# Moving gate multiplications from stage results into weights and expert rows

## What was changed

The gate of an attention is multiplied into its output weights by GpSimd after they have been loaded (for attention 1 also into the output bias row), and `residual` only adds. In the mixture the gate is multiplied into each pair of experts' rows after the bias add, with one more VectorE instruction for each of the 8 pairs, and `combine` waits for it. The mixture's three 128x1024 instructions at the end (divide, gate, add) become one fused multiply and add for each of the 8 tiles. The routed experts' gate stays as it was. The other lines count the semaphores' steps anew.

```diff
--- before.py
+++ after.py
@@ -50,10 +50,11 @@
 
 GATE_STEPS = 3
 CONV_STEPS = 7
-LINK_STEPS = CONV_STEPS + GATE_STEPS + 3
+LINK_STEPS = CONV_STEPS + GATE_STEPS + 2 + NT
 NORM_STEPS = 5
 ROUTE_STEPS = 20
-GP_STEPS = 1 + GROUPS * (NT - 3)
+GP_STEPS = 3 + GROUPS * (NT - 3)
+RES_STEPS = 5
 BATCH_STEPS = LINK_STEPS + ROUTE_STEPS
 TILES1 = NT + E1
 GROUPS1 = TILES1 // 4
@@ -125,6 +126,7 @@
         bv_s = sb("bv_s", [P, 256])
         wo = sb("wo", [P, PAIRS, P])
         bo1 = sb("bo1", [1, P])
+        bo1_gated = sb("bo1_gated", [1, P])
 
 
         QA = [sb(f"QA{i}", [P, T], FR) for i in range(2)]
@@ -844,7 +846,7 @@
                 for t in range(3, NT):
                     values0(i - 1, t)
                 pe.wait_ge(s["p2_exp"], 1 + (h0 + HEADS) * NT)
-                pe.wait_ge(s["wo_in"], (b + 1) * 16)
+                pe.wait_ge(gp_link, b * GP_STEPS + 1)
                 for p in range(3):
                     output_of_pair(p, p == 0, False)
                 for t in range(NT):
@@ -1094,10 +1096,10 @@
                 for p in range(PAIRS):
                     pair(p)
                 last = PAIRS - 1
-                pe.wait_ge(s["wo_in"], (b + 1) * 16)
+                pe.wait_ge(gp_link, b * GP_STEPS + 3)
                 pe.wait_ge(s["p2_exp"], 2 * NT * (n0 + PAIRS))
                 for t in range(NT):
-                    pe.matmul(banks(0, P, t * P), ones_row[:, 0:P], bo1[:, :], start=t % 4 == 0, stop=False,
+                    pe.matmul(banks(0, P, t * P), ones_row[:, 0:P], bo1_gated[:, :], start=t % 4 == 0, stop=False,
                               skip_group_check=True)
                 for t in range(5, NT):
                     output_of_pair(2 * (t - 5), False, False)
@@ -1204,7 +1206,7 @@
 
                 def combine(st):
 
-                    pe.wait_ge(xd_out, 1 + j0 + st + 1)
+                    pe.wait_ge(dv_link, b * BATCH_STEPS + CONV_STEPS + GATE_STEPS + 1 + st + 1)
                     for t in range(NT):
                         mm = pe.matmul(banks(4, P + 1, t * 256), E[:, st, t * P:(t + 1) * P], eo[:, st, :],
                                        start=(st == 0 and t % 2 == 0), stop=(st == NT - 1), skip_group_check=True)
@@ -1261,7 +1263,7 @@
                     elif g == 1:
                         pe.wait_ge(xs_in[1], (b + 1) * 32)
                     if g == 1:
-                        pe.wait_ge(res_link, (b + 1) * 8)
+                        pe.wait_ge(res_link, (b + 1) * RES_STEPS)
                     if g >= 2:
                         pe.wait_ge(xs_T, b * GROUPS1 + g - 1)
                     for i in range(4):
@@ -1722,11 +1724,10 @@
                 dve.tensor_scalar(hT[:, 1:1 + BANK], banks(0, BANK), col[:, scale:scale + 1], col[:, shift:shift + 1],
                                   ALU.mult, ALU.add).then_inc(hT_low, 1)
 
-            def residual(b, k, y, g, gated=xn[:, :, :]):
-
-                step = Chain(dve, res_link, b * 8 + 2 * k)
-                step.done(dve.tensor_tensor(gated, y, g.unsqueeze(1).to_broadcast([P, NT, P]), ALU.mult))
-                step.done(dve.tensor_tensor(x[:, :, :], x[:, :, :], gated, ALU.add))
+            def residual(b, at, y):
+
+                step = Chain(dve, res_link, b * RES_STEPS + at)
+                step.done(dve.tensor_tensor(x[:, :, :], x[:, :, :], y, ALU.add))
 
             def rows_of(b, k):
 
@@ -1928,7 +1929,7 @@
                 dve.tensor_tensor(se_parts[1][:, :], seT[:, :], se_parts[0][:, :], ALU.subtract).then_inc(se_low, 1)
                 dve.wait_ge(s["o_full"], 1 + b + 1)
                 dve.wait_ge(s_xc, 3 * b + 1)
-                residual(b, 0, tiles(banks(0)), rows_of(b, 0))
+                residual(b, 0, tiles(banks(0)))
 
             def attention1(b):
                 s = S[1]
@@ -2075,7 +2076,7 @@
                 for p in range(PAIRS):
                     pair(p)
                 dve.wait_ge(S[1]["o_full"], 1 + b + 1)
-                residual(b, 2, tiles(banks(0)), rows_of(b, 4))
+                residual(b, 2, tiles(banks(0)))
 
             def mixture(b):
                 for i in range(2 * NT):
@@ -2110,6 +2111,8 @@
 
                     dve.wait_ge(xd_full, x0 + 4 * j + 5)
                     dve.tensor_tensor(eo[:, j, 0:P], banks(0, P), bd_rows[:, j, :], ALU.add).then_inc(xd_out, 1)
+                    dve.wait_ge(xd_out, 1 + b * NT + j + 1)
+                    dve.tensor_tensor(eo[:, j, 0:P], eo[:, j, 0:P], rows_of(b, 3), ALU.mult).then_inc(dv_link, 1)
 
                 dve.wait_ge(xw[1], (b + 1) * 64)
                 for e in range(E0):
@@ -2119,11 +2122,12 @@
                 expert_rows(NT - 1)
                 dve.wait_ge(cb_full, b + 1)
                 dve.reciprocal(rsl[:, :], wide[:, :, P]).then_inc(dv_link, 1)
-                dve.wait_ge(dv_link, b * BATCH_STEPS + CONV_STEPS + GATE_STEPS + 2)
-                dve.tensor_tensor(xn[:, :, :], wide[:, :, 0:P], rsl[:, :].unsqueeze(2).to_broadcast([P, NT, P]),
-                                  ALU.mult).then_inc(dv_link, 1)
-                dve.wait_ge(dv_link, b * BATCH_STEPS + CONV_STEPS + GATE_STEPS + 3)
-                residual(b, 1, xn[:, :, :], rows_of(b, 3))
+                dve.wait_ge(dv_link, b * BATCH_STEPS + LINK_STEPS)
+                for t in range(NT):
+                    ins = dve.scalar_tensor_tensor(out=x[:, t, :], in0=wide[:, t, 0:P], scalar=rsl[:, t:t + 1],
+                                                   in1=x[:, t, :], op0=ALU.mult, op1=ALU.add)
+                ins.then_inc(res_link, 1)
+                dve.wait_ge(res_link, b * RES_STEPS + 2)
 
             def experts(b):
                 step = Chain(dve, dv_link, b * BATCH_STEPS + LINK_STEPS)
@@ -2174,7 +2178,11 @@
                     dve.wait_ge(y_silu, 1 + y0 + k + 1)
                     dve.tensor_tensor(ac1[k % 2], banks(4), sg1[k % 2], ALU.mult).then_inc(y_act, 1)
                 dve.wait_ge(y_dn, 1 + y0 + SHARED)
-                residual(b, 3, tiles(banks(6)), rows_of(b, 5), tiles(sg1[0]))
+                gated = tiles(sg1[0])
+                dve.tensor_tensor(gated, tiles(banks(6)), rows_of(b, 5).unsqueeze(1).to_broadcast([P, NT, P]),
+                                  ALU.mult).then_inc(res_link, 1)
+                dve.wait_ge(res_link, b * RES_STEPS + 4)
+                residual(b, 4, gated)
 
                 def sorted_product(g):
 
@@ -2286,13 +2294,24 @@
                 pool.wait_ge(s_x, (b + 1) * 16)
                 pool.sem_inc(s_held, 1)
                 pool.tensor_copy(x[:, :, :], x_next).then_inc(s_xc, 1)
+                pool.wait_ge(S[0]["wo_in"], (b + 1) * 16)
+                pool.sem_inc(s_held, 1)
+                pool.wait_ge(dv_link, b * BATCH_STEPS + CONV_STEPS + GATE_STEPS)
+                pool.sem_inc(s_held, 1)
+                pool.tensor_tensor(wo[:, :, :], wo[:, :, :], mod[:, ds(b, 1), 0:P].to_broadcast([P, PAIRS, P]),
+                                   ALU.mult).then_inc(gp_link, 1)
                 pool.wait_ge(xf_low, b + 1)
                 pool.wait_ge(ln_high, (NT // 2) * (b * LN_CALLS + 3))
                 pool.tensor_tensor(xfa[:, :, 0:P], xn[:, :, :], norm_aff[:, 0, :].unsqueeze(1).to_broadcast([P, NT, P]),
                                    ALU.mult).then_inc(gp_link, 1)
-                pool.wait_ge(gp_link, b * GP_STEPS + 1)
+                pool.wait_ge(gp_link, b * GP_STEPS + 2)
                 pool.tensor_tensor(xfa[:, :, 0:P], xfa[:, :, 0:P], norm_aff[:, 1, :].unsqueeze(1).to_broadcast([P, NT, P]),
                                    ALU.add).then_inc(xfa_out, 1)
+                pool.tensor_tensor(bo1_gated[:, :], bo1[:, :], mod[0:1, ds(b, 1), 4 * P:5 * P].squeeze(1), ALU.mult)
+                pool.wait_ge(S[1]["wo_in"], (b + 1) * 16)
+                pool.sem_inc(s_held, 1)
+                pool.tensor_tensor(wo[:, :, :], wo[:, :, :], mod[:, ds(b, 1), 4 * P:5 * P].to_broadcast([P, PAIRS, P]),
+                                   ALU.mult).then_inc(gp_link, 1)
 
                 s = S[1]
 
@@ -2319,7 +2338,7 @@
                             ins = pool.tensor_tensor(Vafter[:, t, :], after, V1[g % 2][:, t + 1, :], ALU.add)
                             if t:
                                 ins.then_inc(gp_link, 1)
-                                pool.wait_ge(gp_link, b * GP_STEPS + 1 + g * (NT - 3) + NT - 2 - t)
+                                pool.wait_ge(gp_link, b * GP_STEPS + 3 + g * (NT - 3) + NT - 2 - t)
                         ins.then_inc(s["later"], 1)
                     pool.wait_ge(s["den_ps"], 1 + n)
                     pool.wait_ge(s["f_exp"], 2 * n + 2)
```

## What the kernel has to compute

```python
x = L0_attn_hidden_states
# mod: six rows of 128 for each batch: sa, ca, ga, sb, cb, gb
h = _layernorm(x, axis=-1) * (1 + ca) + sa
x = x + ga * _L0_attn_ref(h, ...)      # ends in: out @ w_o.T
h = _layernorm(x, axis=-1) * (1 + cb) + sb
x = x + gb * _L0_ffn_ref(h, ...)       # soft mixture of 16 experts, ends in:
#   eout = einsum('besf,efo->beso', gate * up, Wd) + bd[None, :, None, :]
#   return einsum('bns,bso->bno', combine, eout)     combine: softmax over slots
# layer 1, with its own mod
h = _layernorm(x, axis=-1) * (1 + ca) + sa
x = x + ga * _L1_attn_ref(h, ...)      # ends in: einsum('bqnh,nhe->bqe', ...) + Bias_output
h = _layernorm(x, axis=-1) * (1 + cb) + sb
x = x + gb * _L1_ffn_ref(h, ...)       # top-1 routed experts and a shared one
return x
```

## Baseline

| | |
|---|---|
| median of 3 runs | 2270.39 us (2270.01 to 2271.42) |
| the profiled execution, its own time | 2269.63 us |
| span of its trace | 2267.8 us |
| TensorE matmul busy | 1984.8 us (88%) |
| VectorE busy | 1444.2 us (64%) |
| ScalarE busy | 971.0 us (43%) |
| GpSimd busy | 572.7 us (25%) |
| chain that ended last, by engine | PE 61%, DVE 16%, issue 11%, ACT 6%, DMA 3% |
| granted TensorE clock, mean | 0.922 |

### Profiler output for the unedited kernel

One profiled execution on the slowest core, in us unless ns is written; L12 is line 12 of the kernel. 1 busy time (PEld: TensorE's weight loads), 2 busy tenths in 40 slices (PEclk: granted clock), 3 DMA queues, 4 the chain that ended last, 5 costly groups with the idle time before them and its releaser, 6 DMA issues.

```text
span 2267.8 us, 31835 instructions
## 1 busy us (share of the span) xinstructions
PE 1984.8 (88%) x10080; PEld 1175.0 (52%) x10080; DVE 1444.2 (64%) x2432; ACT 971.0 (43%) x1358; POOL 572.7 (25%) x543
## 2 busy tenths in 40 slices
PE   6899999996996999997768999999969889999975
PEld 3444444443783555556544444444448755555554
DVE  5678777866417776852366787778662377776432
ACT  2445444441224566551234444444413156656411
POOL 0000000000001687884120000000000037797931
PEclk7899999998887999997969999999979879999977
DMA  2366666678000000000514666666760000000015
GB/s 92 80 142 147 143 148 143 143 163 237 21 1 10 1 10 6 1 1 29 159 33 102 144 148 146 154 151 151 167 203 1 1 10 10 2 6 1 1 61 148
DMA packets 84846, 187.99 MB, mean 83 GB/s; under 512 B 17697, under 2 KB 46754, under 8 KB 83106
## 3 DMA queue, kind: packets, MB, share of 16 engines
q1 hardware_dynamic: 83650, 183.76, 32.3%
q0 software_dynamic: 1024, 2.10, 0.3%
HBM read 178.47 MB, written 8.91 MB: 83 GB/s over the span
## 4 chain that ended last, share of the span: by engine, by line
PE 61%; DVE 16%; issue 11%; ACT 6%; DMA 3%; SPq 1%; POOL 1%; DVEq 0%; ACTq 0%; POOLq 0%
PE PS L794 9%; PE PS L766 5%; PE PS L730 5%; PE PS L905 3%; PE PS L945 3%; PE PS L965 3%; DVE mx L1837 3%; PE PS L751 3%; PE PS L756 3%; PE PS L1136 3%; PE PS L948 2%; PE PS L860 2%; PE PS L1191 2%; DMA V<-weight_rows 2%; DVE mrow L1971 2%
## 5 line engine op out<-in xcount | busy, mean ns | idle before, releaser
L1837 DVE TENSOR_REDUCE mx<-PS 128x8 f32<-128x512 f32 x512 | 330.5, 685 | 181.8 <-PE PS L730 170.4
L2337 POOL TENSOR_TENSOR Esum<-Esum,EE 128x512 f32<-128x512 f32 (+3 forms) x320 | 337.5, 1084 | 16.5 <-POOL Esum L2337 10.1
L1866 DVE TENSOR_TENSOR EE<-EE,V 128x1024 f32<-128x1024 f32 x256 | 302.8, 1218 | 45.9 <-DMA V<-weight_rows 45.5
L1457 ACT ACTIVATE EE<-PS 128x1024 f32<-128x1024 f32 x256 | 260.3, 1025 | 143.3 <-PE PS L756 141.4
L2291 POOL TENSOR_TENSOR U<-xn,norm_aff 128x1024 f32<-128x1024 f32 x2 | 4.7, 2356 | 1084.0 <-DVE QA L2262 1084.0
L794 PE MATMUL PS<-EE,Vlater 128*64 128x512 f32 x1024 | 251.9, 611 | 9.1 <-ACT U L1423 8.3
L1971 DVE TENSOR_REDUCE mrow<-PS 128x1 f32<-128x512 f32 (+3 forms) x384 | 203.0, 551 | 86.7 <-PE PS L908 67.4
L730 PE MATMUL PS<-KA,QA 128*128 128x512 f32 x512 | 204.6, 451 | 33.9 <-DVE mx L1837 24.4
L751 PE MATMUL PS<-QA,KA 128*128 128x512 f32 x512 | 184.9, 442 | 0.0
L1541 ACT ACTIVATE EE<-PS 128x1024 f32<-128x1024 f32 (+2 forms) x192 | 137.8, 738 | 105.8 <-PE PS L948 103.8
L730 PEld LDWEIGHTS PS<-KA,QA 128*128 128x128 f32 x512 | 97.3, 195 | 132.8 <-DVE mx L1837 88.5
(11 more groups left out here) (306 smaller groups left out, 3310.3 us busy)
## 6 DMA issues: line engine op xcount, KB each, us to landing
V<-weight_rows SPq DMA_DIRECT2D x512, 256.0 KB, 5.5
EE<-in_w SPq DMA_DIRECT2D x48, 192.0 KB, 2.7
V<-in_Wg SPq DMA_DIRECT2D x4, 1024.0 KB, 6.3
EE<-in_Wu SPq DMA_DIRECT2D x4, 1024.0 KB, 11.4
EE<-in_Wd SPq DMA_DIRECT2D x4, 1024.0 KB, 13.4
sorted_out<-U SPq DMA_DIRECT2D x12, 256.0 KB, 3.1
wo<-in_wo SPq DMA_DIRECT2D x5, 512.0 KB, 3.9
wq_s<-in_wq SPq DMA_DIRECT2D x17, 128.0 KB, 2.9
```

Of the source, the lines that this page charges most:

```text
L1457: act.activation(EE[i % 2][:, t, :], banks(2 * (t % 2)), ACT.Exp, scale=QSCALE).then_inc(s["p2_exp"], 1)
L1837: dve.tensor_reduce(mx[:, t, half * 8:half * 8 + 8], banks(5 + x % 2, BANK).rearrange("p (c k) -> p c k", c=8), AX, ALU.max).then_inc(s["p ...
L1866: dve.tensor_tensor(EE[i % 2][:, t, :], EE[i % 2][:, t, :], weight_ring[a % 2][:, odd, :], ALU.mult).then_inc(p3_mul, 1)
L2337: ins = pool.tensor_tensor(Esum[:, h, lo:hi], Esum[:, h, lo:hi], e_tile(t)[:, h, lo - t * P:hi - t * P], ALU.add)
```

## Timing with the edit

Run time stayed within half a per cent, down by 0.36%.

| | before | after |
|---|---|---|
| median | 2269.62 us (20 runs) | 2261.47 us (20 runs) |
| span of the trace shown | 2267.8 us | 2260.1 us |
| granted clock, mean | 0.922 | 0.924 |

The changed kernel is faster: the ratio is 0.9964, with a 95% interval of 0.9950 to 0.9977, which is 8.2 us of 2270 (5.2 to 11.3 us). The forecast was 2262 us, 8.4 us less. One run says little here: the changed kernel's twenty lie between 2250.04 and 2272.03 us, and this scatter is part of what follows. One of the kernel before's twenty runs took 2538.56 us, the other nineteen 2257.92 to 2272.28; it was a slow run, and the ratio is of the fast ones.

What follows compares the result with a forecast made beforehand. The prediction took the kernel as one serial chain of stages, with every touched place on it. Savings of 5.0 plus 3.7 us made 8.7 us off, giving 2261.7; it predicted 2262 us, range 2256 to 2268.

Steps and rivals of the forecast that it cites:

- The mechanism: Whole kernel: TensorE idles after attention and mixture until VectorE finishes, so passes removed there shorten it, 8.7 us in sum.
- The attentions' gate passes: After both attentions in both batches: the gate multiply goes, saving 4 x 1.26 = 5.0 us.
- The mixture's end: Three full passes of 3.86 us become eight fused instructions of about 2.2 us, saving 3.2 to 4.2 us over two batches.
- The added work hides: Expert-row gate products, about 0.3 us each, hide behind TensorE's matmuls; GpSimd's 2.35 us weight products end before use.
- The clock: TensorE's clock may fall elsewhere: one more half-clock stretch per batch costs 11 us, giving 2273; chance of slower 0.04.

## Review

### Why the prediction was right

**The main cause.** The change takes full VectorE passes out of stretches in which TensorE has nothing to do until VectorE is done; its busy time in them is 0.00 us, before and after. In the traces the gate pass after each attention is gone, 1.26 us four times (from its start to the next statistic 2.51 us before, 1.25 after), and the mixture's end, from the last reciprocal to the next statistic, is 1.69 us shorter twice (from 5.57 to 3.88 us): 8.4 us together. The whole became 8.2 us faster (5.2 to 11.3). That passes in this place lengthen the kernel was shown by putting eight more of them behind the attentions of the kernel before: it became 8.6 us slower (2.7 to 14.5), where eight times 1.26 us is 10.1. The length of one pass is the trace's; the total only says that a pass costs more than nothing and less than twice its length.

The forecast was 2262 us and 2261.47 was measured. The mechanism was as forecast; that the total came within 1 us is in part luck, since the twenty runs of the changed kernel lie between 2250.04 and 2272.03 us and the interval of the gain is 6 us wide.

**The attentions' gate passes**, taken as 5.0 us for the four: each residual showed that saving, 1.25 to 1.26 us, in both batches. The Trainium skill, VectorE: DVE Perf Modes, in its section on fixed extra latency per instruction, gives (N+151)/0.96 ns for a float32 tensor_tensor add; that is 1.22 us for 1024 elements and 0.29 for 128. The trace agrees: the add to x takes 1.22 us, the experts' bias add 0.29.

**The mixture's end**, taken as 1.6 to 2.1 us saved per batch with eight fused instructions at about 2.2 us: they took 2.16 us, and the saving was 1.69 us, in the lower part of the range; the middle used for the sum, 3.7 us for both batches, was 0.3 us too high. Most of it is not the fusion. With the gate moved but the end left as two full passes, those took 2.52 us, against 3.89 for the three passes before and 2.20 for the fused instructions: 1.37 us come from the gate's pass and 0.32 from fusing. Eight small instructions at 0.27 us each hardly beat two large ones at 1.23. The same section of the Trainium skill says that a single large tile pays the exposed latency once and many small tiles pay it for each tile; the trace agrees, as an eighth of the elements takes 0.27 us, which is over a fifth of 1.23.

**The added work hides**, as was said. Without the sixteen gate products on the experts' rows, the stretch from the reciprocal ahead of the experts to the mixture's last one took 65.90 us in batch 0, with them 65.91, at the same clock of 0.87, and that kernel's ratio to the kernel before was 0.9968 (0.9945 to 0.9992) against 0.9964 for the whole change. GpSimd's product on the weights of attention 0 was done at 73.5 us and first used at 524.9; the one for attention 1 ran in time in which GpSimd idled in the mixture.

**The clock**, named as what could spoil the sum. It moved single stages by as much as the edit, but not to one side: the mean granted clock was 0.922 in the trace before and 0.924 after. Outside the six shortened stretches the changed kernel's trace is 0.7 us longer in sum. Attention 1 alone was 2.8 and 1.7 us longer, with TensorE busy 2.4 and 2.5 us longer on the same 1752 matmuls, at a granted clock of 0.93 where it was 0.94. The last stage of batch 1 was 2.8 us shorter with its residual's saving taken off, and most of that is not the clock: TensorE was busy only 0.7 us less there, but it waited 2.25 us before its matmuls on the rows sorted by expert where it had waited 4.37 us, put down to the DMA of these rows. GpSimd had issued the last of the DMAs that sort them 2.62 us after the one before it, against 4.43 in the kernel before; why is not shown. The clock's part can be read off single rows. Here is TensorE in attention 1 of batch 0, in the kernel before and then in the changed one, the same eight matmuls:

```profile
989.33 1.72 PE L965 MATMUL PS<-EE,V 128*64 128x384 f32 x8
```
```profile
985.87 3.26 PE L967 MATMUL PS<-EE,V 128*64 128x384 f32 x8
```

and at 61 us of attention 0, before GpSimd's first new instruction at 71 us, again before and after:

```profile
61.60 0.63 PE L751 MATMUL PS<-QA,KA 128*128 128x512 f32 x2
```
```profile
61.66 1.05 PE L753 MATMUL PS<-QA,KA 128*128 128x512 f32 x2
```

By then the two programs had run the same work, and the changed one was at the lower clock for longer, which left it 1.0 us behind at 66 us. So this difference is no effect of the added work, which had not begun. Such differences are also why totals of single parts mislead here: with only the attentions' gates moved the kernel came out 10.7 us faster (6.4 to 15.0), more than the 5.0 us of its passes, and with only the mixture's part of the change 0.2 us (4.3 faster to 3.9 slower), against 3.4 us of its own. In the trace of the former the stretch with the experts' 392 matmuls took 58.09 us in batch 0, at the full clock, where it took 65.91 in the kernel before at 0.87; in batch 1 it took 66.00, so this explains that trace and not the median. The two parts add up to 11 us, the whole gave 8.2, the rows give 8.4; the whole's interval (5.2 to 11.3) holds all three. Whether the attention part's extra was chance alone stays open: its interval just excludes 5.0 us, and no run tells a lasting shift from luck in nine runs. The last stage, attention 1's residual and the routed experts, was on the mean 2.5 and 2.4 us shorter in the four traces with gated attention weights than in the four with plain ones (added passes taken off), where the pass accounts for 1.26; but it scatters by about as much from trace to trace (72.5 to 75.8 us in batch 0 with gated weights), so a cause beyond the pass is not shown. That an added pass on the chain costs twice its length through the clock is excluded: eight of them would then have given a ratio of 1.009, and it was 1.0038 (1.0012 to 1.0064). For the mixture, its divide pass done three times, four passes more in all, gave 1.0013 (0.9986 to 1.0039) and leaves it open by the total; in its trace attention 1 was 2.4 us shorter in one batch and 4.4 us longer in the other, so there was no steady giving back.

### What to carry to other kernels

A scale by channel at the end of a stage can be moved into the stage's last weights or rows, where it runs in another engine's shadow; count only the passes that stood between the last matmul and the next stage's first instruction, at their own length. Fusing a divide and an add saved little here, where the fused form was cut into eight small instructions: 0.32 us, against 1.37 for the pass that moved away. When runs scatter by more than the effect, compare the edited stretches in the traces, at the same clock, before believing a total.

### What the runs showed that was not expected

The stretch with the experts' 392 matmuls, which no edit changed, had three lengths: 58.09 us at a granted clock of 1.00, 65.91 at 0.87, and 67.5 at 0.85. Short stretches at 1.2 GHz also fell where TensorE was busy all the time. Here are 21 us near the end of attention 1, batch 0 (busy time by engine, then the clock), before and after, and the 32 matmuls with the output weights that lie in them:

```profile
1017.00:1038.00 21.00, 21.00 (x153) 13.95 (x152) 6.51 (x6) 5.61 (x12) 20.36 (x19) 1.00 0.01 2
...
1031.37 3.84 PE L860 MATMUL PS<-wo,U 128*128 128x128 f32 x32
```
```profile
1017.00:1038.00 21.00, 21.00 (x144) 14.42 (x140) 5.51 (x6) 4.65 (x11) 20.44 (x19) 0.92 0.01 1
...
1030.47 5.35 PE L862 MATMUL PS<-wo,U 128*128 128x128 f32 x32
```

They took 5.35 us and not 3.84. In batch 1 the same 32 matmuls were slow in both kernels, before and after:

```profile
2149.42 5.46 PE L860 MATMUL PS<-wo,U 128*128 128x128 f32 x32
```
```profile
2145.86 5.47 PE L862 MATMUL PS<-wo,U 128*128 128x128 f32 x32
```

In the four traces with gated attention weights they were slow in both batches (5.19 to 6.69 us), in the four with plain weights in four of eight cases; whether the change favours this is not shown, and eight traces are few. What is shown is that the granted clock falls differently from run to run: of the changed kernel's twenty runs the three fastest (2250.04 to 2251.88 us) had a mean clock of 0.928 to 0.930, the three slowest (2265.53 to 2272.03 us) 0.918 to 0.920. They span 22 us, nearly three times the gain. The Trainium skill, TensorE: Matmul & The Clock Gate, under "What's actually happening", says of the start of a kernel that the number of slow matmuls is run-variable. At 61 us the same two matmuls together took 0.63 us in one trace and 1.05 in the other, and these traces show the same in the middle of a long kernel, in the 3.84 against 5.35 us above.
